# Whole-width convolution matmuls and a mix that writes the output layout directly

## The chip, the cores and the metric

One core of a Trainium2 chip runs the whole kernel. The metric is device time in microseconds of one execution, the median of several. A smaller number is better.

## The reference, cut to what matters

The input x is (4, 64, 32, 32) in float32. A deformable 3x3 convolution with batch norm and SiLU is added to it; then, on the tokens t of 64 channels, a spectral block. The second part is where the change lies:

```python
t = _to_tokens(x)                              # (4, 1024 or less per branch, 64)
u = _ln_t(t)
# for each of 16 filters k: causal convolution of u with phi[:, k],
# once plain and once with alternating signs, then a 64x64 matrix for each
out = einsum('btkd,k,kde->bte', U_plus, sigma**0.25, M_phi_plus)
out = out + einsum('btkd,k,kde->bte', U_minus, sigma**0.25, M_phi_minus)
out = out + sum_i shift(u, i) @ M_u[i]         # i = 0, 1, 2
# four branches, each on the first T // (1, 2, 4, 8) positions, weighted and summed
t = t + out
```

The reference takes `T = x.shape[1]` of the tokens; the four branches differ only in their matrices and in where they end, so the kernel adds the matrices once for each of four segments of positions.

## The kernel before, in words

Positions are split by parity: a plain and a sign-alternating convolution become one convolution of the even inputs and one of the odd ones. In the code `src` is the parity of the input, `p` that of the output, `b2` one of two batches that are worked on together, and C = 64, P = 128.

**Passes.** The spectral part runs in eight passes n = 0 to 7. A pass is one pair of batches (bp = n // 4) and one block of 2 x 128 positions (j = n % 4). In a pass k goes over the 16 filters. TensorE does, for each k:

- `convolve(k)` (L853): for both b2, for each earlier block j2 = 0 to j, three terms (u_hi with the filter's high half, u_hi with its low half, u_lo with the high half; all 16 bit) and two parities src. Each is a matmul with 64 weight columns (the channels) and 2 x 128 filter columns. The two parities write to the lower and the upper 64 partitions of one PSUM bank (`conv_ps[b2]`). A k has 12 (j + 1) of these matmuls.
- `mix(k - 1)` (L865): the 64x64 matrices in float32 on the copied products `u_conv` of the filter before. It sums over 128 partitions (both src) into `acc_ps[n % 2]`, columns 0 to 255. The program makes two instructions of each float32 matmul. In the profile 128*64 ahead of the form is rows * columns of the weights.

ScalarE copies `conv_ps[b2]` to `u_conv`, times a scale (L632, `copy_products`), one instruction of 128x256 for each b2. TensorE waits for that copy (`conv_copied`) before it writes the bank again.

**The output.** Before, `mix` puts output parity p on partitions C*p and the batches side by side in columns, while the residual (L875, a matmul of x_tok with a permutation) and the three shifts of M_u (L885) write the other way, batches on partitions and parities in columns, to columns 256 to 511 of the bank. So at the end of a pass ScalarE copies the mixed half to SBUF (`mixed`, L664), and `turn_pass` (L829), put into the next pass behind k = 1, adds it to the other half with four float32 matmuls with slices of the identity. `store_pass` then copies to `o_sb` (L640) and issues the output DMA (L643) on ScalarE's queue. For the last pass both stand at the end.

**Guests.** Into each pass n up to 6 the work for the two token rows r = 2n + 2 and 2n + 3 of the next pass is put by hand (`HOSTED_AT`): `turn_values` (L791, L792) at k = 3 and 11, `convolve_values` (L801) at 4 and 12, `turn_convolved` (L807) at 5 and 13, `turn_tokens` (L812) at 10 and 15, each behind `mix(k - 1)`. ScalarE has the matching copies (L598, L599, L603, L608, L613). Between turn_convolved and turn_tokens VectorE does the activation and the layer norm (L451 to L474); VectorE also weighs the gathered corners (L439 to L443), which GpSimd fetches by 288 indirect DMAs (L264). VectorE works in a fixed order, and `weigh` of the next rows stands ahead of `finish` of the second row.

All order on an engine is the order of the program; between engines there are semaphores only. Other lines that the text uses: L698 repeats a matmul at the start to keep TensorE busy, L745 turns offsets back.

## Time and profile before

| | |
|---|---|
| median of 3 executions | 519.24 us (517.77 to 521.41) |
| the profiled execution | 525.1 us, span 522.9 us |
| TensorE matmul busy | 420.3 us (80%), 5596 instructions |
| VectorE, GpSimd, ScalarE busy | 311.0, 290.1, 176.7 us |
| granted TensorE clock, mean of the span | 0.889 of 2.4 GHz |
| L853, u_hi and u_lo | 2560 and 1280 matmuls, 275 and 274 ns each |
| L865 | 640 instructions, 349 ns mean |

The duration of a matmul is longer than its distance to the next one, since matmuls are pipelined: durations of one line can't be added up. Where a text below speaks of a slot, it means the distance from the start of one matmul (or of one pair that starts together) to the next. The profile counts busy time once where instructions overlap. The chain of waits goes back from the last instruction to what released each one.

### The profile page before, as it was taken

What the parts mean: (1) busy time and instruction counts of PE and PEld (TensorE: products, weight loads), DVE (VectorE), ACT (ScalarE), POOL (GpSimd) and SP (SyncE); (2) the same over time, 40 slices, a digit from 0 to 9 for tenths busy, and PEclk for the clock granted to TensorE, in tenths of its full rate; (3) what the DMA queues carried; (4) which work ended last, traced back from release to release, by engine and by line L of the source; (5) the groups of instructions that cost most, each with busy time, mean ns of one, the idle gap of its engine ahead of it and who ended that gap; (6) DMA issues with size and microseconds to landing.
All of it is one profiled execution on the core that took longest, in us unless ns stands there. A gap on an engine that the chain in (4) does not pass through costs nothing.

```text
span 522.9 us, 13102 instructions
## 1 busy us (share of the span) xinstructions
PE 420.3 (80%) x5596; PEld 347.7 (66%) x5596; DVE 311.0 (59%) x755; ACT 176.7 (34%) x413; POOL 290.1 (55%) x295
## 2 busy tenths in 40 slices
PE   4838834229675995899989999966999799989997
PEld 3414523128563884688869998755787499869996
DVE  4989756686949477649490655887848826140000
ACT  3113411104530553244413333543355144423322
POOL 2005777777777777777777776377777740000000
PEclk9967975557976999799979999998799799989999
DMA  5958989733333333333333333133433330000000
GB/s 142 188 162 254 299 234 341 223 100 102 103 101 102 112 102 102 102 113 102 109 105 112 109 94 104 51 106 97 114 108 96 109 84 1 3 1 13 1 3 11
DMA packets 46550, 57.75 MB, mean 110 GB/s; under 512 B 16554, under 2 KB 36914, under 8 KB 46493
## 3 DMA queue, kind: packets, MB, share of 16 engines
q0 software_dynamic: 13824, 37.77, 24.8%
q1 hardware_dynamic: 25781, 16.70, 11.5%
q10 hardware_dynamic: 6888, 2.46, 2.5%
q8 instruction: 44, 0.72, 0.6%
q14 instruction: 13, 0.11, 0.1%
HBM read 54.59 MB, written 6.78 MB: 117 GB/s over the span
## 4 chain that ended last, share of the span: by engine, by line
PE 49%; POOL 22%; DVE 11%; issue 9%; DMA 4%; SPq 2%; ACT 1%; ACTq 0%; POOLq 0%
PE bank L853 31%; POOL G L264 22%; PE bank L865 7%; PE bank L885 3%; PE bank L801 2%; PE bank L791 2%; DMA corner_table<-padded 2%; DVE sil L452 1%; PE bank L875 1%; PE bank L812 1%; DMA off_bias<-in_L_conv_mask_b_dram 1%; DMA padded<-n_uT 1%; SPq L224 1%; SPq L228 1%; DVE st L284 1%
## 5 line engine op out<-in xcount | busy, mean ns | idle before, releaser
L264 POOL DMA_INDIRECT G<-corner_table,idx x288 | 287.4, 998 | 135.5 <-issue 86.6
L853 PE MATMUL bank<-filt,u_hi 128*64 128x256 f16 x2560 | 223.4, 275 | 0.6 <-ACT u_conv L632 0.5
L853 PE MATMUL bank<-filt,u_lo 128*64 128x256 f16 x1280 | 179.8, 274 | 0.0
L632 ACT ACTIVATE u_conv<-bank,f_scale 128x256 f32<-128x256 f32 x256 | 117.6, 474 | 157.7 <-PE bank L853 156.0
L853 PEld LDWEIGHTS bank<-filt,u_hi 128*64 128x64 f16 x2560 | 139.4, 109 | 21.4 <-issue 7.7
L439 DVE TENSOR_TENSOR G<-G,bank 128x2304 f32<-128x2304 f32 x32 | 81.6, 2551 | 38.2 <-DMA G<-corner_table,idx 37.9
L865 PE MATMUL bank<-u_conv,mixw 128*64 128x256 f32 (+1 forms) x640 | 80.6, 349 | 0.2 <-issue 0.2
L853 PEld LDWEIGHTS bank<-filt,u_lo 128*64 128x64 f16 x1280 | 74.0, 110 | 0.8
L812 PE MATMUL bank<-ident_swap,u_tok 128*128 128x128 f32 x32 | 10.0, 402 | 49.8 <-DVE u_lo L474 49.8
L440 DVE TENSOR_TENSOR G<-G 128x1152 f32<-128x1152 f32 x32 | 43.5, 1358 | 1.1
L812 PEld LDWEIGHTS bank<-ident_swap,u_tok 128*128 128x128 f32 x32 | 6.2, 241 | 55.6 <-DVE u_lo L474 53.7
L865 PEld LDWEIGHTS bank<-u_conv,mixw 128*64 128x64 f32 x640 | 40.4, 140 | 2.0 <-issue 1.7
L443 DVE TENSOR_TENSOR V<-G 128x576 f32<-128x576 f32 x32 | 24.4, 761 | 26.5 <-PE bank L792 25.6
L791 PE MATMUL bank<-ident_swap,V 128*128 128x128 f32 x128 | 23.0, 315 | 20.4 <-issue 12.4
L451 DVE TENSOR_SCALAR expo<-expo 128x128 f32<-128x128 f32 x16 | 3.6, 227 | 55.0 <-ACT expo L608 55.0
L791 PEld LDWEIGHTS bank<-ident_swap,V 128*128 128x128 f32 x128 | 17.0, 162 | 25.6 <-issue 25.4
L598 ACT COPY vT<-bank 128x512 f32<-128x512 f32 x32 | 17.2, 589 | 43.6 <-PE bank L792 43.6
L801 PE MATMUL bank<-vT,w_main 128*64 128x128 f32 (+1 forms) x320 | 23.2, 297 | 3.6 <-ACT vT L599 3.6
L801 PEld LDWEIGHTS bank<-vT,w_main 128*64 128x64 f32 (+1 forms) x320 | 20.7, 152 | 6.5 <-issue 4.9
L613 ACT COPY n_uT<-bank 128x128 f32<-128x128 f32 x16 | 4.3, 267 | 58.0 <-PE bank L812 58.0
L885 PE MATMUL bank<-n_uT,mu 64*64 64x256 f32 (+1 forms) x120 | 19.6, 489 | 0.0
L764 PE MATMUL bank<-filt,w_diag 64*128 64x512 f32 x32 | 10.0, 670 | 10.3 <-DVE w_diag L390 10.3
(155 smaller groups left out, 340.1 us busy)
## 6 DMA issues: line engine op xcount, KB each, us to landing
filt<-filter_rows SPq DMA_DIRECT2D x16, 514.0 KB, 9.7
G<-corner_table,idx POOLq DMA_INDIRECT x288
corner_table<-padded SPq DMA_DIRECT2D x8, 544.5 KB
mixw<-in_x_dram SPq DMA_DIRECT2D x2, 512.0 KB, 6.2
filt<-in_L_ffn_M_phi_plus_dram SPq DMA_DIRECT2D x8, 128.0 KB, 5.7
filt<-n_L_ffn_M_phi_minus_dram ACTq DMA_DIRECT2D x8, 128.0 KB, 5.9
padded<-n_uT SPq DMA_DIRECT2D x16, 64.0 KB
out_dram<-o_sb ACTq DMA_DIRECT2D x8, 128.0 KB, 1.7
```

The costliest lines, as they stand in the source:

```text
L264: pool.indirect_dma_start(G[:, k, tap, :], None, table[bp], bass.IndirectOffsetOnAxis(ap=idx[:, q % 2, k, tap:tap + 1], axis=0)).then_inc( ...
L439: link(dve.tensor_tensor(g, g, w, ALU.mult))
L440: link(dve.tensor_tensor(G[:, k, :, 0:2 * C], G[:, k, :, 0:2 * C], G[:, k, :, 2 * C:4 * C], ALU.add))
L443: dve.tensor_tensor(V[:, b2].rearrange("s (t c) -> s t c", c=C), G[:, k, :, 0:C], G[:, k, :, C:2 * C], ALU.add).then_inc(v_ready[b2], 1)
L598: act.copy(vT[:, b2, 0:4, :], val_ps[b2][:].rearrange("k (m s) -> k m s", m=4))
L632: act.activation(u_conv[:, k % 2, b2], conv_ps[b2][:, 0:2 * P].rearrange("c (p a) -> c p a", p=2), ACT.Copy, scale=f_scale[:, k:k + 1]).th ...
L791: pe.transpose(val_ps[b2][:, P * m:P * m + P], V[:, b2, P * m:P * m + P], ident)
L801: last = pe.matmul(y_chan_ps[C * b2:C * b2 + C, :], w_main[0:rows, m, :], vT[0:rows, b2, m, :], start=(m == 0), stop=(m == 4))
L812: pe.matmul(tok_ps[r // 2 % 2], u_tok[:], swap, start=True, stop=True).then_inc(u_turned, 1)
L853: last = pe.matmul(conv_ps[b2][C * src:C * src + C, 0:2 * P].rearrange("c (p a) -> c p a", p=2), u[:, NJ * bp + j2, b2, src], h, start=(j2 ...
L865: last = pe.matmul(acc[C * p:C * p + C, 0:2 * P].rearrange("e (b a) -> e b a", b=2)[:, :, a0:a1], mixw[:, s, p, C * k:C * k + C], u_conv[: ...
L885: pe.matmul(acc[half, 2 * P:4 * P].rearrange("e (p a) -> e p a", p=2)[:, :, a0:a1], mu[half, s, lag, :], u, start=False, stop=False, skip_ ...
```

## The change

Four things are done together:

- For j > 0 a convolution matmul takes both output parities' channels at once: 128 weight columns (src, channel) and 2 x 129 filter columns, one column more on each side. The even and the odd input need filters one column apart, so both find their columns in the 129. Matmuls per k: 6 (j + 1) instead of 12 (j + 1). For j = 0 it is as before.
- For j > 0 `copy_products` copies each src half by itself (64 partitions, other columns for each): two instructions for each b2.
- `mix` writes batches to partitions and parities to columns, with one matmul for each (p, b2) of 128 columns (64 for j = 0), instead of one for each p of 256 (128). It writes where L875 and L885 write, now columns 0 to 255.
- `mixed`, `turn_pass` and two semaphores are dropped. The copy to `o_sb` and the output DMA stand at the end of the pass.

```diff
--- before.py
+++ after.py
@@ -33,6 +33,7 @@
 SEGS = [(0, HALF // 8), (HALF // 8, HALF // 4), (HALF // 4, HALF // 2), (HALF // 2, HALF)]
 RSQRT_SEED = float(0x5F3759DF)
 TAP_HALVES = (range(0, 5), range(5, 9))
+NCOL = P + 1
 WARM_UP = 9
 
 
@@ -111,7 +112,6 @@
         mu = sb("mu", [P, 4, 3, C])
         u_conv = sb("u_conv", [P, 2, 2, 2, P])
         o_sb = sb("o_sb", [P, 2, 2 * P])
-        mixed = sb("mixed", [P, 2, P])
 
         filt = sb("filt", [P, K * 2 * HLEN])
         filt_h = filt[:].bitcast(F16).rearrange("s (k p h c) -> s k p h c", k=K, p=2, h=2)
@@ -173,7 +173,7 @@
         filt_loaded = [sem(f"filt_loaded{k}") for k in range(K)]
         conv_done = [sem(f"conv_done{i}") for i in range(2)]
         conv_copied = [sem(f"conv_copied{i}") for i in range(2)]
-        pass_mixed, mixed_copied, pass_turned = sem("pass_mixed"), sem("mixed_copied"), sem("pass_turned")
+        pass_mixed = sem("pass_mixed")
         out_copied, out_stored = sem("out_copied"), [sem(f"out_stored{i}") for i in range(2)]
         dve_step = sem("dve_step")
 
@@ -629,25 +629,22 @@
 
                 for b2 in range(2):
                     act.wait_ge(conv_done[b2], K * n + k + 1)
-                    act.activation(u_conv[:, k % 2, b2], conv_ps[b2][:, 0:2 * P].rearrange("c (p a) -> c p a", p=2), ACT.Copy,
-                                   scale=f_scale[:, k:k + 1]).then_inc(conv_copied[b2], 1)
-
-            def store_pass(n):
-
-                act.wait_ge(pass_turned, n + 1)
-                if n >= 2:
-                    act.wait_ge(out_stored[n % 2], 16 * (n // 2))
-                act.copy(o_sb[:, n % 2, :].rearrange("e (a p) -> e p a", p=2),
-                         acc_ps[n % 2][:, 2 * P:4 * P].rearrange("e (p a) -> e p a", p=2)).then_inc(out_copied, 1)
-                act.wait_ge(out_copied, n + 1)
-                act.dma_start(ap(out, (n // NJ) * 2 * C * T + 2 * P * (n % NJ), [[T, P], [1, 2 * P]]),
-                              o_sb[:, n % 2, :]).then_inc(out_stored[n % 2], 16)
+                    if n % NJ == 0:
+                        act.activation(u_conv[:, k % 2, b2], conv_ps[b2][:, 0:2 * P].rearrange("c (p a) -> c p a", p=2), ACT.Copy,
+                                       scale=f_scale[:, k:k + 1]).then_inc(conv_copied[b2], 1)
+                        continue
+                    for src in range(2):
+                        half = slice(C * src, C * src + C)
+                        c = conv_ps[b2][half, :]
+
+                        first, stride = ((1, NCOL), (NCOL, 1 - NCOL))[src]
+                        c = bass.AP(c.tensor, c.offset + first, [c.ap[0], [stride, 2], [1, P]])
+                        last = act.activation(u_conv[half, k % 2, b2], c, ACT.Copy, scale=f_scale[half, k:k + 1])
+                    last.then_inc(conv_copied[b2], 1)
 
             for n in range(NQ):
                 for k in range(K):
                     copy_products(n, k)
-                    if n and k == 1:
-                        store_pass(n - 1)
                     if n == NQ - 1:
                         continue
                     for p, (values_at, y_at, turn_at, tokens_at) in enumerate(HOSTED_AT):
@@ -661,8 +658,13 @@
                         if k == tokens_at:
                             copy_tokens(r)
                 act.wait_ge(pass_mixed, n + 1)
-                act.copy(mixed[:], acc_ps[n % 2][:, 0:2 * P].rearrange("e (b a) -> e b a", b=2)).then_inc(mixed_copied, 1)
-            store_pass(NQ - 1)
+                if n >= 2:
+                    act.wait_ge(out_stored[n % 2], 16 * (n // 2))
+                act.copy(o_sb[:, n % 2, :].rearrange("e (a p) -> e p a", p=2),
+                         acc_ps[n % 2][:, 0:2 * P].rearrange("e (p a) -> e p a", p=2)).then_inc(out_copied, 1)
+                act.wait_ge(out_copied, n + 1)
+                act.dma_start(ap(out, (n // NJ) * 2 * C * T + 2 * P * (n % NJ), [[T, P], [1, 2 * P]]),
+                              o_sb[:, n % 2, :]).then_inc(out_stored[n % 2], 16)
             for stored in out_stored:
                 act.wait_ge(stored, 16 * NQ // 2)
 
@@ -820,16 +822,6 @@
                 turn_convolved(r)
                 turn_tokens(r)
 
-            def turn_pass(n):
-
-                pe.wait_ge(mixed_copied, n + 1)
-                for p in range(2):
-                    half = slice(C * p, C * p + C)
-                    for b2 in range(2):
-                        last = pe.matmul(acc_ps[n % 2][C * b2:C * b2 + C, 2 * P + P * p:3 * P + P * p], ident[:, half],
-                                         mixed[:, b2, :], start=False, stop=False, skip_group_check=True)
-                last.then_inc(pass_turned, 1)
-
             for n in range(NQ):
                 bp, j = divmod(n, NJ)
                 seg0, nseg = unit_ranges(j)
@@ -844,15 +836,23 @@
                         pe.wait_ge(filt_loaded[k], 16)
                     for b2 in range(2):
                         pe.wait_ge(conv_copied[b2], START + K * n + k)
-                        for j2 in range(j + 1):
-                            lag = P * (j - j2)
+                        if j == 0:
+
                             for e, (u, part) in enumerate(((u_hi, 0), (u_hi, 1), (u_lo, 0))):
                                 for src in range(2):
-                                    h = filt_h[:, k, src, part, lag + 2 - src:lag + 2 - src + P]
+                                    h = filt_h[:, k, src, part, 2 - src:2 - src + P]
                                     h = bass.AP(h.tensor, h.offset, [h.ap[0], [(1, -1)[src] * 2 * HLEN + src, 2], [1, P]])
                                     last = pe.matmul(conv_ps[b2][C * src:C * src + C, 0:2 * P].rearrange("c (p a) -> c p a", p=2),
-                                                     u[:, NJ * bp + j2, b2, src], h,
-                                                     start=(j2 == 0 and e == 0), stop=(j2 == j and e == 2))
+                                                     u[:, NJ * bp, b2, src], h, start=(e == 0), stop=(e == 2))
+                            last.then_inc(conv_done[b2], 1)
+                            continue
+                        for j2 in range(j + 1):
+                            c0 = 1 + P * (j - j2)
+                            for e, (u, part) in enumerate(((u_hi, 0), (u_hi, 1), (u_lo, 0))):
+                                h = filt_h[:, k, :, part, c0:c0 + NCOL]
+                                last = pe.matmul(conv_ps[b2][:, 0:2 * NCOL].rearrange("c (t a) -> c t a", t=2),
+                                                 u[:, NJ * bp + j2, b2].rearrange("s p c -> s (p c)"), h,
+                                                 start=(j2 == 0 and e == 0), stop=(j2 == j and e == 2))
                         last.then_inc(conv_done[b2], 1)
 
                 def mix(k):
@@ -862,9 +862,10 @@
                     pe.sem_inc(pe_marks, 1)
                     for s, a0, a1 in ranges:
                         for p in range(2):
-                            last = pe.matmul(acc[C * p:C * p + C, 0:2 * P].rearrange("e (b a) -> e b a", b=2)[:, :, a0:a1],
-                                             mixw[:, s, p, C * k:C * k + C], u_conv[:, k % 2, :, p, a0:a1],
-                                             start=False, stop=False, skip_group_check=True)
+                            for b2 in range(2):
+                                last = pe.matmul(acc[C * b2:C * b2 + C, P * p + a0:P * p + a1], mixw[:, s, p, C * k:C * k + C],
+                                                 u_conv[:, k % 2, b2, p, a0:a1], start=False, stop=False,
+                                                 skip_group_check=True)
                     return last
 
                 if n >= 2:
@@ -872,7 +873,7 @@
                 pe.wait_ge(u_copied, START + 2 * n + 2)
 
                 for p in range(2):
-                    pe.matmul(acc[:, 2 * P + P * p:3 * P + P * p], x_tok[:, n, p].rearrange("s b c -> s (b c)"), swap,
+                    pe.matmul(acc[:, P * p:P * p + P], x_tok[:, n, p].rearrange("s b c -> s (b c)"), swap,
                               start=p == 0, stop=False, skip_group_check=True)
 
                 for lag in range(3):
@@ -882,15 +883,13 @@
                             half = slice(C * b2, C * b2 + C)
                             u = uT[half, src, bp, 1 + P * j + shift + a0:1 + P * j + shift + a1]
                             u = bass.AP(u.tensor, u.offset, [u.ap[0], [(src1 - src) * BP * (1 + HALF) + shift1 - shift, 2], u.ap[-1]])
-                            pe.matmul(acc[half, 2 * P:4 * P].rearrange("e (p a) -> e p a", p=2)[:, :, a0:a1], mu[half, s, lag, :], u,
+                            pe.matmul(acc[half, 0:2 * P].rearrange("e (p a) -> e p a", p=2)[:, :, a0:a1], mu[half, s, lag, :], u,
                                       start=False, stop=False, skip_group_check=True)
 
                 for k in range(K):
                     convolve(k)
                     if k:
                         mix(k - 1)
-                    if n and k == 1:
-                        turn_pass(n - 1)
                     if n == NQ - 1:
                         continue
                     for p, (values_at, y_at, turn_at, tokens_at) in enumerate(HOSTED_AT):
@@ -904,7 +903,6 @@
                         if k == tokens_at:
                             turn_tokens(r)
                 mix(K - 1).then_inc(pass_mixed, 1)
-            turn_pass(NQ - 1)
 
 
 def unit_ranges(j):
```

## Rows read from the trace of the kernel before

**Rows 1.** The page: granted clock in 40 slices, and the chain that ended last.

```profile
...
PEclk9967975557976999799979999998799799989999
...
PE 49%; POOL 22%; DVE 11%; issue 9%; DMA 4%; SPq 2%; ACT 1%; ACTq 0%; POOLq 0%
...
```

**Rows 2.** Sums by stretch: length, busy time and (records) of each engine, granted clock.

```profile
...
212.40:265.10 52.70, 50.45 (x733) 43.29 (x731) 33.59 (x76) 20.04 (x46) 40.20 (x42) 0.95 0.37 106
265.10:327.10 62.00, 61.19 (x925) 54.01 (x923) 32.26 (x76) 20.25 (x46) 45.76 (x47) 0.96 0.37 105
...
465.60:519.80 54.20, 53.56 (x862) 49.08 (x862) 0.00 (x0) 16.32 (x35) 0.00 (x0) 0.98 0.02 5
...
```

**Rows 3.** Chain of waits, 190 to 216 us: start, length, what.

```profile
...
196.34 2.75 DMA G<-corner_table,idx
...
204.03 0.96 DVE sil L452
...
210.64 0.79 PE bank L812 x2
...
```

**Rows 4.** Timeline: start, length, engine, work, [idle before it <- who ended that].

```profile
...
199.92 0.28 ACT L608 ACTIVATE expo<-bank 128x128 f32<-128x128 f32 x1 [0.21 <-PE bank L807]
...
326.07 0.38 PE L812 MATMUL bank<-ident_swap,u_tok 128*128 128x128 f32 x1 [0.81 <-DVE u_lo L474]
...
352.12 0.45 PE L791 MATMUL bank<-ident_swap,V 128*128 128x128 f32 x1 [2.99 <-issue]
...
397.45 0.42 PE L791 MATMUL bank<-ident_swap,V 128*128 128x128 f32 x2 [0.72 <-issue]
...
```

**Rows 5.** Chain of waits, 226 to 256 us (pass 2).

```profile
...
233.34 2.11 PE bank L853 x36
235.45 0.43 PE bank L865 x4
235.88 1.99 PE bank L853 x36
...
248.52 0.59 PE bank L791 x4
249.11 0.11 PE bank L792
249.22 0.44 PE bank L791 x4
...
```

**Rows 6.** Chain of waits, 318 to 336 us (end of pass 3, start of pass 4).

```profile
...
326.56 0.58 PE bank L865 x4
...
331.16 0.44 PE bank L865 x8
...
```

**Rows 7.** Chain of waits, 374 to 420 us (pass 5).

```profile
...
375.33 0.44 PE bank L829 x8
...
389.17 1.32 PE bank L853 x24
...
```

**Rows 8.** Timeline of TensorE, two groups whose weights are 128 columns wide.

```profile
...
12.49 1.46 PE L698 MATMUL bank<-ident_swap 128*128 128x384 f32 x4
...
69.76 0.72 PE L745 MATMUL bank<-ident_swap,filt 128*128 128x64 f32 x5
...
```

**Rows 9.** Timeline of ScalarE, 380.5 to 382.3 us.

```profile
...
380.57 1.07 ACT L598 COPY vT<-bank 128x512 f32<-128x512 f32 x2 [1.19 <-PE bank L792]
381.53 0.37 ACT L599 COPY vT<-bank 64x256 f32<-64x256 f32 x1
381.79 0.83 ACT L632 ACTIVATE u_conv<-bank,f_scale 128x256 f32<-128x256 f32 x2
```

**Rows 10.** Timeline, the end of the last pass.

```profile
...
518.49 0.44 PE L865 MATMUL bank<-u_conv,mixw 128*64 128x256 f32 x2 [0.18 <-issue]
...
519.18 0.37 ACT L664 COPY mixed<-bank 128x256 f32<-128x256 f32 x1 [0.79 <-PE bank L865]
...
520.31 0.38 ACT L640 COPY o_sb<-bank 128x256 f32<-128x256 f32 x1 [0.76 <-PE bank L829]
...
```

## The prediction

> **What bounds the kernel now.** I read the page first. The chain that ended last is half TensorE and a fifth GpSimd [rows 1], so two stretches have two different limits. Then I cut the span at the starts of the eight passes (n = 0 to 7; a start is the first L875) and summed each engine. From pass 2 on TensorE is busy 50.45 of 52.70 us, 61.19 of 62.00, and in the last pass 53.56 of 54.20 [rows 2]. What ends passes 0 and 1 is read from the chain: at 196.34 it is a gather that lands, then VectorE's work on it, then the activation of the second row of pass 1, which begins its reciprocal at 204.03, and its tokens at 210.64 [rows 3]. ScalarE had that row's exponential done at 199.92 + 0.28 = 200.20, so TensorE could have been 3.6 us later in pass 1 without moving anything (VectorE's first step on it starts 0.26 before 204.03) [rows 3, 4]. Hence what TensorE gains or loses before 212.4 us costs nothing up to 3.6 us, and what it gains or loses after that counts, less what its waits absorb. Those waits come at the end of a pass, where turn_tokens at k = 15 waits for the normalised row (0.81 us in pass 3, which is the shortest of passes 1 to 6; passes 2 and 6 have over 2), and before turn_values (2.99 in pass 4, 0.72 in pass 5) [rows 4].
>
> **Convolutions, j > 0: half the matmuls, the same time.** In pass 5 one k (two batches, 24 matmuls of 64 weight columns) takes 1.32 us; in pass 2, 36 take 1.99 [rows 5, 7]. That is 0.055 us each, while 256 columns at 2.4 GHz need 0.107. So the two column halves already stream side by side, a pair per 0.110 us. The change has one 128-wide matmul of 258 columns for each pair: 258/2.4 = 0.1075, plus the few ns that every matmul shows. It saves about 0.5 ns a slot if the weights load unseen. Four L698 with 128-wide weights and 2 x 384 columns take 1.46 us; with 0.49 of that for the last one's length, the distance is 0.32, equal to 768 columns at 2.4 GHz, so a 128-wide load hides there. L791, 128-wide and 128 columns, runs four in 0.44 with new weights each [rows 5]. The other end is L745, five in 0.72 with only 2 x 64 columns to stream: less 0.27 for the last one's length, 0.112 us a slot, which can only be the load [rows 8]. Passes 2, 3, 5, 6 and 7 have 1536 slots: between -0.8 and +2.3 us. I take -0.8 (16-bit weights, with L791 the nearest row).
>
> **Convolve to mix and back: a new price.** Before, convolve (128*64) and mix (128*64) follow each other without a gap: mix is 0.43 for 2 x 0.2135 of streaming, turn_pass after mix is 0.44 for four slots, and the convolution behind the mix takes its plain 1.99 [rows 5, 7]. Wherever TensorE crosses to a 128*128 piece and back it pays: the convolution of 36 behind an L807 takes 2.11 instead of 1.99 (+0.12); four L791 behind a mix take 0.59 instead of 0.44 (+0.15) [rows 5]; the mix behind the 128*128 L812 takes 0.58 instead of 0.43 (+0.15) [rows 6]. After the change every convolution with j > 0 is 128*128 and every mix is still 128*64, so each k crosses twice: 0.15 into the mix and 0.12 to 0.15 back, 0.28 in sum. A bound from below is 0 (L792, written 128*64, follows L791 with no gap [rows 5]); I take the 0.28, because the mix writes both halves of the partitions as L865 does at 326.56. At k = 3, 5, 10, 11 and 13 a 128*128 guest (turn_values, turn_convolved, turn_tokens) stands behind the mix: there two crossings were paid before, and the return now costs nothing, so the net is +0.03. At k = 4 and 12 the guest is 128*64 and the k is plain.
> The rows show the price; the Trainium skill (TensorEngine Tiling (Array Packing), Key Properties) has the reason: changing the tiling mode, not merely the tile, drains the engine. By that rule all 0.28 is paid; by the gapless L791 to L792 nothing would be. The crossings of rows 5 and 6 agree with the rule but for that one.
>
> In passes 2, 3 and 6 the path runs to turn_convolved at k = 13. Up to there stand eight plain k (8 x 0.28 = 2.24), four with guests (0.12) and one entry to a mix (0.15): +2.5. Behind it stand 0.3 more, inside the wait for the tokens. Removed: turn_pass at k = 1, 0.44 [rows 7]. Mix with eight instructions of 128 columns instead of four of 256: 0.44 against 0.43 [rows 6, 7], +0.1 over the pass. Convolution slots -0.1. Net +2.05 each, **+6.1** for three passes.
>
> **Pass 5** has waits. To turn_convolved at k = 5: 3 x 0.28 + 0.03 + 0.15 - 0.44 = +0.6, which moves VectorE's chain as well. Then four plain k and the rest to turn_values, +1.2, of which the 0.72 wait swallows part: +0.45. From there to k = 13: +0.3. **+1.4.**
>
> **Pass 4 (j = 0)** keeps its convolution and its mode. It loses turn_pass (-0.44). Its mix becomes 16 instructions of 64 columns. Four slots take 0.44 now [rows 6]; eight slots are 0.44 if only columns count and 0.90 if each costs L745's 0.112 [rows 8]. I take 0.5, five times before turn_convolved at k = 5, and as much again in its second part: +0.4, up to +2.3. **0.**
>
> **Pass 7** has no guests and no wait: 14 x 0.28 = 3.9, -0.44, +0.15 mix, -0.2 slots. Last mix: it waited 0.18 for ScalarE's copy already, and that copy is now two pieces, +0.37 (below), behind which the entry into the mix at k = 15 hides. End: the output copied at 520.31 can start at 519.18, where the mixed copy stood: -1.13 [rows 10]. **+2.7.**
>
> **ScalarE.** For j > 0 copy_products has four instructions a k instead of two, on 64 partitions. Fewer partitions are not cheaper: 64x256 takes 0.37 [rows 9] and 128x256 takes 0.37 [rows 10]. Back to back, two products take 0.83, so 0.37 is the pitch and each batch is copied 0.37 later; the four need 1.47 us of a k that takes 1.75 on TensorE in passes 1 and 5 [rows 7, 9]. One batch's loop there: convolve 0.66, copies 0.83, and 0.26 to hand over (the mixed copy starts at 519.18, a mix of 0.43 after 518.49 and 0.26 more [rows 10]), 1.75; the new k lasts 2.0. It is hidden. If that cover went (guests: the value copies hold it for 1.2 us [rows 9], so ScalarE is behind for a k), it costs up to 0.5 a guest, some 2 us over passes 1 and 5. The copy and DMA issue that move from k = 1 to the pass's end stand before copy_products(n+1, 0), and TensorE has L875, L885 and a whole convolution to do meanwhile; nobody waits but the next copies. out_copied is waited for a pass later. The output DMA goes out on ScalarE's queue as before, about a k earlier in the order. SP and POOL queues pass nothing new.
>
> **Sum:** 6.1 + 1.4 + 0 + 2.7 = +10.2 us. Pass 1 gets later by 1.9 - 0.44 and is inside its 3.6. The profiled execution took 525.1 us (span 522.9, 2.2 around it), 5.9 over the median of 519.24; it becomes 535.3. The median becomes **529.4 us**. Own range: 4.5 less if only the start of each crossing counts (0.19 a pair, 47 pairs on the path), up to 7 more from weight loads, pass 4 and ScalarE: 525 to 536.
>
> **Rivals.**
> 1. The drain isn't paid, as between L791 and L792 [rows 5]. Then the 47 pairs and the extra entries (13.2 + 0.9) fall out, and turn_pass and the end are left: 519.24 - 4 = 515 us, not slower. For it speaks one gapless crossing, against it the three kinds of rows 5 and 6 that pay. This decides the sign: under 0.07 us a pair the kernel is no slower. 12%.
> 2. The clock. TensorE's clock is granted at half speed at some starts of passes, behind the waits for the tokens: digits 5 and 6 of the PEclk row [rows 1]; passes 2 and 3 have 0.95 and 0.96 [rows 2]. A mean of 0.95 over 52.7 us is 5.3 us at 1.2 GHz, of which half, 2.6, is lost. Shorter waits (by 0.3) could keep two passes at 2.4 GHz: 524 us, 5%. The new gaps could add two such stretches: 535 us, 6%.
> 3. The 128-wide loads are not hidden. The Trainium skill (TensorE: Matmul & The Clock Gate, The mechanism) says that a load overlaps a running matmul only where the row groups differ; here they are the same 128 rows. In rows: a load is at most L745's 0.112; if half of that stood behind each slot, 0.055 on 1536 slots is 84 us, and the time 603 to 613. L698 and L791 speak against it [rows 5, 8]. 3%.
> 4. ScalarE becomes the bound of passes 1 and 5: +2, 531 us. For it: 1.47 of copies plus guests; against: the longer k. 8%.
>
> **Numbers.** Forecast 66%. A measurement of this kernel tells about 1% from no change. Below 514.0 lies only a part of rival 1 with rival 2: 5%. 514.0 to 524.4: the rest of rival 1 and rival 2's better side, 13%. Above: 82%. The range leaves rival 3 and half of rival 1 out: 519.5 to 536.5.
>
> **What would show it.** L853 in forms 128*128 128x258, some 0.110 apart in a k; behind each mix a first block longer by 0.12 to 0.15, and each mix 0.58 instead of 0.43; a k of 2.03 us in pass 5, 2.70 in pass 2, 3.35 in passes 3 and 7; pass 2 at about 54.8, pass 7 about 2.7 longer; the start of pass 2 within a microsecond of 212.4. A mix of 0.43 right behind a 128*128 convolution makes the forecast wrong; so does a slot of 0.16.

## The result and the profile after

The changed kernel takes **533.12 us** (median of 10, 530.12 to 535.54) against 519.03 for the kernel before beside it (517.23 to 523.58): ratio 1.0257, 95% interval 1.0223 to 1.0291. It is slower, as forecast; 529.4 was forecast from 519.24, +10.2, and by the ratio it is +13.3 us. The profiled execution took 534.07, span 531.9. The ratio is of medians; the profiles are single executions.

The page, with the lines of [rows 1] again:

```profile
...
PEclk9968975558986998899989999987999899989999
...
PE 56%; POOL 15%; DVE 12%; issue 7%; DMA 4%; ACT 2%; SPq 2%; POOLq 0%
...
```

Then the passes (the columns as in [rows 2]; passes 2, 3, 4, 5 and 7 of the changed kernel, then passes 4, 5 and 7 of the kernel before):

```profile
...
211.90:266.60 54.70, 52.70 (x501) 40.37 (x499) 32.24 (x76) 34.65 (x77) 41.90 (x43) 0.97 0.36 103
266.60:330.30 63.70, 63.16 (x597) 49.64 (x595) 32.97 (x76) 34.65 (x77) 44.52 (x45) 0.97 0.34 98
330.30:369.90 39.60, 29.98 (x545) 26.72 (x543) 33.54 (x76) 17.87 (x45) 25.91 (x26) 0.90 0.30 86
369.90:416.50 46.60, 42.30 (x405) 30.43 (x403) 32.46 (x76) 34.66 (x77) 35.75 (x36) 0.97 0.36 104
...
471.00:531.90 60.90, 57.67 (x530) 44.03 (x528) 0.00 (x0) 30.74 (x66) 0.00 (x0) 0.97 0.02 5
...
```

```profile
...
327.10:367.70 40.60, 30.34 (x425) 25.48 (x423) 33.74 (x76) 18.28 (x46) 26.59 (x27) 0.93 0.30 87
367.70:413.00 45.30, 40.74 (x541) 32.85 (x539) 33.34 (x76) 19.83 (x46) 34.62 (x36) 0.91 0.37 106
...
465.60:522.90 57.30, 54.02 (x866) 49.30 (x864) 0.00 (x0) 16.71 (x36) 0.00 (x0) 0.98 0.02 7
...
```

Pass 2 takes 54.7 us instead of 52.7 and pass 3 63.7 instead of 62.0 [rows 2]. Pass 4 (330.3 to 369.9) is a microsecond shorter than before, and pass 7, taken to the end of the span, 60.9. Before, pass 7 to the end of the span at 522.9 was 57.3, so that is +3.6. The granted clock has to be read with them: it is 0.97 in passes 2 and 3, where it was 0.95 and 0.96 [rows 2]. At 0.95, 52.7 us held 5.3 us at 1.2 GHz, at 0.97, 54.7 hold 3.3. Half of that time is lost, so the changed kernel's execution was luckier by a microsecond in pass 2. In pass 5 the clock hides more: 46.6 us against 45.3 is +1.3, but the mean clock is 0.97 against 0.91. TensorE was busy for 6.5 us at 1.2 GHz in that pass before, and for 2.5 after; the 4 us less are worth some 2, so at an equal clock pass 5 is about 3.3 us longer (an estimate from these rows). So the difference of the two spans (+9.0) understates the change.

The chain of waits in pass 2, against [rows 5]:

```profile
...
233.96 2.01 PE bank L853 x18
235.98 0.59 PE bank L866 x8
236.56 2.12 PE bank L853 x18
238.68 0.59 PE bank L866 x8
...
```

Eighteen matmuls of 258 columns take 2.12 us behind a mix, where 36 of 256 took 1.99, and the mix takes 0.59, where it took 0.43. The block at 233.96 stands behind an L809 (the old L807), which is 128*128 itself: it takes 2.01, where the block behind L807 took 2.11. The crossing has changed place: it is paid by whoever comes behind the other form. A plain k is 2.71 us.

### The profile page after: what moved, and what is told of

It reads as the page before. It is cut to its first block, busy times and chain, and to the rows that moved or that the text cites. A ratio compares the mean times of both kernels' runs of the same rounds, so it can differ in the third digit from the quotient of the medians.

```text
span 531.9 us, 10982 instructions
## 1 busy us (share of the span) xinstructions
PE 434.6 (82%) x4444; PEld 330.3 (62%) x4444; DVE 311.3 (59%) x755; ACT 263.4 (50%) x597; POOL 292.4 (55%) x295
## 4 chain that ended last, share of the span: by engine, by line
PE 56%; POOL 15%; DVE 12%; issue 7%; DMA 4%; ACT 2%; SPq 2%; POOLq 0%
PE bank L853 34%; POOL G L264 15%; PE bank L866 10%; PE bank L886 3%; PE bank L803 3%; PE bank L793 2%; ACT u_conv L642 2%; DVE sil L452 1%; DMA corner_table<-padded 1%; PE bank L814 1%; PE bank L876 1%; PE bank L845 1%; DMA off_bias<-in_L_conv_mask_b_dram 1%; SPq L228 1%; DVE st L285 1%
## 5 line engine op out<-in xcount | busy, mean ns | idle before, releaser
L642 ACT ACTIVATE u_conv<-bank,f_scale 64x256 f32<-64x256 f32 x384 | 179.9, 468 | 94.6 <-PE bank L853 88.4
L853 PE MATMUL bank<-filt,u_hi 128*128 128x258 f16 x1152 | 199.4, 274 | 1.2 <-ACT u_conv L642 0.7
L853 PE MATMUL bank<-filt,u_lo 128*128 128x258 f16 x576 | 157.0, 273 | 0.0
L853 PEld LDWEIGHTS bank<-filt,u_hi 128*128 128x128 f16 x1152 | 104.0, 96 | 35.0 <-issue 12.3
L866 PE MATMUL bank<-u_conv,mixw 128*64 128x128 f32 (+1 forms) x1280 | 85.4, 264 | 0.5 <-issue 0.5
L866 PEld LDWEIGHTS bank<-u_conv,mixw 128*64 128x64 f32 x1280 | 60.9, 140 | 21.3 <-issue 20.7
L853 PEld LDWEIGHTS bank<-filt,u_lo 128*128 128x128 f16 x576 | 55.1, 96 | 9.5
L633 ACT ACTIVATE u_conv<-bank,f_scale 128x256 f32<-128x256 f32 x64 | 26.9, 470 | 13.7 <-PE bank L845 13.1
L845 PE MATMUL bank<-filt,u_hi 128*64 128x256 f16 x256 | 25.4, 289 | 0.3 <-ACT u_conv L633 0.2
```

What stands on the lines that cost most here:

```text
L633: act.activation(u_conv[:, k % 2, b2], conv_ps[b2][:, 0:2 * P].rearrange("c (p a) -> c p a", p=2), ACT.Copy, scale=f_scale[:, k:k + 1]).th ...
L642: last = act.activation(u_conv[half, k % 2, b2], c, ACT.Copy, scale=f_scale[half, k:k + 1])
L845: last = pe.matmul(conv_ps[b2][C * src:C * src + C, 0:2 * P].rearrange("c (p a) -> c p a", p=2), u[:, NJ * bp, b2, src], h, start=(e == 0) ...
L853: last = pe.matmul(conv_ps[b2][:, 0:2 * NCOL].rearrange("c (t a) -> c t a", t=2), u[:, NJ * bp + j2, b2].rearrange("s p c -> s (p c)"), h, ...
L866: last = pe.matmul(acc[C * b2:C * b2 + C, P * p + a0:P * p + a1], mixw[:, s, p, C * k:C * k + C], u_conv[:, k % 2, b2, p, a0:a1], start=Fa ...
```

## The experiments

Each ran beside the kernel before on the same chip; a ratio is to that kernel, with its 95% interval in brackets. Theory D is the prediction's: TensorE pays 0.27 to 0.28 us a k for going from 128*64 to 128*128 and back. The rivals are that the loss comes from the new mix and the moved output copy (M), from ScalarE's copies (S), or from the slots of the 128-wide matmuls.

**1. The old convolution with the new mix and output** (of the changed kernel, convolve and copy_products are put back):

```diff
-                                last = pe.matmul(conv_ps[b2][:, 0:2 * NCOL].rearrange("c (t a) -> c t a", t=2),
-                                                 u[:, NJ * bp + j2, b2].rearrange("s p c -> s (p c)"), h,
+                                    last = pe.matmul(conv_ps[b2][C * src:C * src + C, 0:2 * P].rearrange("c (p a) -> c p a", p=2),
+                                                     u[:, NJ * bp + j2, b2, src], h,
...
```

> The convolution matmuls and the copies are those of the kernel before; the mix layout, the dropped turn_pass and the copy at the end of the pass are those of the changed one. Theory D (the loss is the crossing between 128*128 and 128*64, 0.27 us a k): no crossing is added, so turn_pass (-0.44 in each of passes 2 to 7) and the end (-1.1) are saved, less some 0.02 us a k for the mix: 4 us under the kernel before, ratio 0.992. Rival M (a good part of the loss comes from the mix with twice the instructions, or from the output copy that moved to the pass's end): at or above the kernel before, ratio 1.00 to 1.01, and gaps ahead of L866-like mixes or at the pass starts.

Measured: 514.73 us, ratio 0.9878 (0.9838 to 0.9919), so 6.3 us under the kernel before (4 were expected, a ratio of 0.992, just outside the interval). Chain of waits of pass 2 (L835 is the convolution, L848 the mix, L804 turn_tokens):

```profile
...
237.00 1.99 PE bank L835 x36
238.98 0.43 PE bank L848 x8
...
244.27 0.42 PE bank L804 x2
244.69 2.11 PE bank L835 x36
...
```

The mix is 0.43 to 0.44 with twice the instructions, and the block of 36 is 1.99 again, 2.11 only behind turn_tokens. Rival M falls: the new layout costs nothing and is the half of the change that gains. This version beats both kernels.

**2. The new convolution, with its two-piece copies, and the old mix, turn_pass and output:**

```diff
-                        last = pe.matmul(conv_ps[b2][C * src:C * src + C, 0:2 * P]...
+                        last = pe.matmul(conv_ps[b2][:, 0:2 * NCOL]...
```

> The 128-wide convolution and the two-piece copies alone; mix, turn_pass and output as before. Theory D: all crossings are paid (mix 0.58 us behind a 128*128 convolution instead of 0.43, convolution 0.12 longer), and nothing is saved: 13.3 + 4 = 17 us over the kernel before, ratio 1.033. Rival M: the loss is mostly gone with the new mix, ratio under 1.02.

Measured: 538.5 us, ratio 1.035 (1.0312 to 1.0388), +18.2 us. With experiment 1's -6.3 the sum is +11.9, and the changed kernel's +13.3 is within the intervals of it. The mix with its old four instructions pays as much (L872 is the convolution, L884 the mix):

```profile
...
237.82 2.12 PE bank L872 x18
239.94 0.58 PE bank L884 x4
...
```

0.58 for a mix of 0.43, 2.12 for a convolution of 1.99. This half of the change holds the crossings, the slots and ScalarE's pieces together; experiment 5 takes them apart.

**3. Fewer crossings.** The mixes of two filters stand together:

```diff
-        u_conv = sb("u_conv", [P, 2, 2, 2, P])
+        u_conv = sb("u_conv", [P, 4, 2, 2, P])
...
-                    if k:
+                    if k and k % 2 == 0:
+                        mix(k - 2)
+                        mix(k - 1)
+                    if k == K - 1:
                         mix(k - 1)
```

> The changed kernel, but the mixes of two filters stand together behind every second convolution (u_conv has four slots instead of two), and mix(14) stays behind convolve(15): 8 places with crossings in a pass instead of 15. Theory D: 7 x 0.27 = 1.9 us less in pass 7, about 2 less in each of passes 2, 3 and 6 (6 crossing pairs fewer and one mix moved past turn_convolved at k = 13), little in pass 5, where the four copies of 0.48 us (1.93 a k) become the bound: 8 us under the changed kernel, 525 us, ratio 1.011. Rival S (ScalarE's four copies set the pace in all passes): no gain over the changed kernel, ratio 1.026, with waits of L853 for u_conv.

Measured: 528.63 us, ratio 1.0163 (1.0124 to 1.0202), 4.9 us under the changed kernel's ratio; 8 were expected. Pass 7, whose plain blocks don't wait for ScalarE, is D's: a pair of k takes 5.47 + 1.02 = 6.49 instead of 2 x 3.38, so one crossing pair of 0.27 is gone.

```profile
...
510.41 5.47 PE bank L853 x48
515.87 1.02 PE bank L866 x16
...
```

Seven such pairs are 1.9 us. The pass is 57.5 us to the end of the span instead of 60.9; the rest fits the granted clock, 1.00 against 0.97, which is worth up to 1.8 us. In pass 2 a pair of k is 5.36 us (239.43 + 1.02 - 235.09) against 2 x 2.71: only 0.06 is gained. Without a mix between them the second convolution takes 2.18 instead of about 2.0; the weight loads of L853 waited 14.9 us for ScalarE's copies in this run, 36 times, where the changed kernel has 6.5 and 22:

```profile
...
235.09 2.12 PE bank L853 x18
...
237.24 2.18 PE bank L853 x18
239.43 1.02 PE bank L866 x16
...
```

Passes 2 and 6 gained 0.7 and 0.9 us in all, where about 2 were expected; pass 3 gained 3.0, but again at a clock of 1.00 against 0.97. Pass 5 gained nothing, and its chain says why (L642 is ScalarE's copy):

```profile
...
390.12 1.02 PE bank L866 x16
391.14 0.79 PE bank L853 x6
391.95 0.47 ACT u_conv L642
...
393.41 0.48 ACT u_conv L642
393.94 0.84 PE bank L853 x6
...
```

The two mixes take 1.02 in one block and the next convolution half 0.79. Then four copies, 0.49 us apart, stand on the chain before TensorE goes on at 393.94. So the runs agree with D's price where ScalarE has room, and where it has not, its copies take most of what pairing saves.

**4. Twice the crossings.** A small 128*128 matmul in the middle of each mix:

```diff
                         for p in range(2):
+                            if p and j:
+                                pe.matmul(acc[:, 3 * P:3 * P + 32], u_hi[:, NJ * bp, 0].rearrange("s p c -> s (p c)"),
+                                          filt_h[:, k, 0, 0, 0:32], start=False, stop=False, skip_group_check=True)
                             for b2 in range(2):
```

> The changed kernel with one more 128*128 matmul of 32 columns (into columns that nobody reads) in the middle of each mix with j > 0, so that each k crosses four times instead of two. Theory D: 0.27 for the two crossings and some 0.05 for the matmul, 0.32 a k; 13 of them count in each of passes 2, 3 and 6 (4.2 us each), some 3 us in pass 5, 4.8 in pass 7: 20 us over the changed kernel, ratio 1.065. Rival (the 0.15 and 0.12 come from the change of operands or type, not of the 128*128 and 128*64 forms): the matmul costs its slot alone, 0.06 x 64 = 4 us, ratio 1.033.

Measured: 556.82 us, ratio 1.0677 (1.0629 to 1.0725), 22 us over the changed kernel (20 expected, 4 by the rival). In the chain of pass 2 L869 is the halves of the mix, L866 the new matmul:

```profile
...
246.52 0.37 PE bank L869 x4
246.89 0.12 PE bank L866
247.01 0.37 PE bank L869 x4
247.38 2.12 PE bank L853 x18
...
```

Two halves of 0.22 have become 0.37 each, and the small matmul between is 0.12, of which most is its own crossing: 0.86 instead of 0.59, +0.27 a k. Over the 64 k that were counted on the path (13 in each of passes 2, 3 and 6, 16 in pass 7 and 9 in pass 5) that is 17 us; in the profiles passes 2 to 7 are 19.6 us longer together. Pass 1 took 51.1 us instead of 47.6, so its slack was used up. Pass 2 starts at 217.6 us instead of 211.9; the 2.2 us of this that are not pass 1's lie in stretches that the edit leaves as they were.

**5. One copy for each batch in the changed kernel:**

```diff
-                    for src in range(2):
...
-                        last = act.activation(u_conv[half, k % 2, b2], c, ACT.Copy, scale=f_scale[half, k:k + 1])
-                    last.then_inc(conv_copied[b2], 1)
+                    act.activation(u_conv[:, k % 2, b2], conv_ps[b2][:, 0:2 * P].rearrange("c (p a) -> c p a", p=2), ACT.Copy,
+                                   scale=f_scale[:, k:k + 1]).then_inc(conv_copied[b2], 1)
```

> The changed kernel with one copy of 128x256 for each batch in all passes, as in the kernel before, so that for j > 0 the products are read one column off (the sums are the wrong columns, the work is the same). ScalarE's share of the loss: in the changed kernel the pieces of one batch start 0.48 us apart, every second convolution of pass 5 waits 0.15 for them, and the exponential behind turn_convolved stands behind the copies. Theory D with a small share of ScalarE: pass 5 is 1 to 1.5 us shorter, the end 0.3 to 0.4, the rest the same: 1.5 to 2 us under the changed kernel, ratio 1.022. Rival S (ScalarE is the main cause): 6 us or more under it, ratio under 1.014.

Measured: 528.39 us, ratio 1.0143 (1.0106 to 1.018). Against the changed kernel's 1.0257 that is 5.9 us, against its second measurement (number 11) 5.4: more than the 1.5 to 2 expected (a ratio of 1.022 lies outside the interval), and at the edge of what rival S asked for (6 us or more, under 1.014). ScalarE's pieces cost some 5 us, which is some two fifths of the changed kernel's loss. They are not the larger part, as the rest shows. What is left of the loss over experiment 1, which differs from this one by the convolution alone, is 1.0143 - 0.9878 = 0.0265, **13.8 us: the crossings and the slots** (by the two intervals, 2.9 us either way). Pass 5 here, where the blocks of two plain k are the same (L843 convolution, L856 mix):

```profile
...
389.00 1.45 PE bank L843 x12
390.45 0.59 PE bank L856 x8
391.04 1.45 PE bank L843 x12
...
```

**6. 256 columns instead of 258:**

```diff
-NCOL = P + 1
+NCOL = P
...
-                        first, stride = ((1, NCOL), (NCOL, 1 - NCOL))[src]
+                        first, stride = ((0, NCOL), (NCOL, -NCOL))[src]
```

> The changed kernel with 2 x 128 columns in a convolution matmul instead of 2 x 129 (the odd parity's outputs take the wrong filter column). Distance of two L853: 0.112 us in the changed kernel, 0.1105 for the pairs before. If the columns set it: 0.111 or less, 0.8 ns a slot, about 1.3 us for 1536 slots. If the load of 128 weight columns sets it (as L745's 0.112): still 0.112 and no change of the time.

Measured: 533.22 us, ratio 1.0234 (1.0191 to 1.0277). The times can't tell the two expectations apart, since the 1.3 us between them are less than the interval; the blocks can. Pass 7, 24 slots in a block:

```profile
...
507.27 2.79 PE bank L853 x24
510.06 0.59 PE bank L866 x8
...
```

2.79 is also the changed kernel's block (below). So two columns more cost nothing. With 0.12 for the crossing, (2.79 - 0.12) / 24 = 0.1113 us a slot, set by something else. That it is the weight load is not shown, only that it isn't the columns.

**7. The copy in two pieces of 128 partitions, in the kernel before:**

```diff
+                    for p in range(2):
+                        last = act.activation(u_conv[:, k % 2, b2, p], conv_ps[b2][:, P * p:P * p + P], ACT.Copy,
+                                              scale=f_scale[:, k:k + 1])
```

> The kernel before, with each batch's products copied in two instructions of 128 partitions x 128 columns instead of one of 128x256. It asks why the pieces of the changed kernel start 0.48 us apart, a whole length and more, when L632 starts 0.37 behind another of 0.47. If the cause is that both pieces have 64 partitions: here the distance is about 0.26, a length of 0.37 less 0.11. If the cause is that both pieces read one bank: 0.37 or more.

One execution, 523.98 us; its time is not used. Timeline of ScalarE:

```profile
...
240.64 0.63 ACT L633 ACTIVATE u_conv<-bank,f_scale 128x128 f32<-128x128 f32 x2 [0.80 <-PE bank L855]
...
```

Two pieces in 0.63 with a length of 0.365 each: 0.27 apart. Reading one bank twice is not what keeps copies apart.

**8. The old convolution, the new mix, paired** (experiments 1 and 3 together, same diffs):

> The convolution and copies before, the new mix and output, and the mixes of two filters together behind every second convolution (four slots of u_conv). No crossing is saved by pairing here but those of guests at odd k, which now follow a convolution: the number stays the same. What moves is one mix (0.44 us) from ahead of turn_convolved at k = 13 to behind it, where the wait for the tokens hides it: 0.4 us in each of passes 2, 3, 5 and 6, 1.6 us under the kernel with the old convolution and the new mix, ratio 0.985. Rival: j = 0 and j = 1 get new waits for the copies and it is no faster than that kernel (0.988).

Measured: 514.42 us, ratio 0.9876 (0.9837 to 0.9914). It is experiment 1's ratio (0.9878); the 0.4 us a pass that moving one mix should have given (0.0025 to 0.003 in sum) can't be told in these intervals. In the two profiles passes 2, 5 and 6 are 0.3 to 0.4 us shorter than in experiment 1's, which agrees with it.

**9. The copy in halves, in the kernel before:**

```diff
+                    for src in range(2):
+                        half = slice(C * src, C * src + C)
+                        last = act.activation(u_conv[half, k % 2, b2], conv_ps[b2][half, 0:2 * P].rearrange("c (p a) -> c p a", p=2),
+                                              ACT.Copy, scale=f_scale[half, k:k + 1])
```

> The kernel before, with each batch's products copied in two pieces of 64 partitions x 256 columns (all passes), the same columns as before. It measures the pieces by themselves, without crossings. If two halves can't overlap whatever their columns are: 0.48 us apart, 1.93 us of copies a k. In passes 1 and 5 a k takes 1.76 on TensorE and in passes 0 and 4 1.1, so ScalarE is the bound there: pass 5 some 3 us longer, pass 4 up to 13 us, passes 2, 3, 6 and 7 up to 0.5 each. If the halves overlap like other copies (0.37 apart): 1.5 us a k, pass 5 unchanged, pass 4 up to 6 us longer.

Measured: 530.31 us, ratio 1.0176 (1.0136 to 1.0217), +9.2 us. The halves are 0.48 apart here too, with the old columns. Pass 4 is 4.1 us longer (44.7 against 40.6, at a clock of 0.99 against 0.93), pass 5 1.0 (46.3 against 45.3, at 0.94 against 0.91), where up to 13 and some 3 were expected. The times alone don't decide between the two expectations; the distance of the pieces does. In pass 4 the copies (L634) now make 49% of the chain, where before much of it ran over VectorE; how much of the 13 those waits took is not measured. TensorE's weight loads now wait for the copies:

```profile
...
PEld bank L856 <- ACT u_conv L634: 31.7, 65, 1.1
...
```

(us in total, times, longest). In the kernel before this row was 1.6 us, 5 times.

**10. Quarters, in the order low, low, high, high, in the kernel before:**

```diff
+                    for src in range(2):
+                        half = slice(C * src, C * src + C)
+                        for p in range(2):
+                            last = act.activation(u_conv[half, k % 2, b2, p], conv_ps[b2][half, P * p:P * p + P], ACT.Copy,
```

> The kernel before, each batch copied in four pieces of 64 partitions x 128 columns, in the order low, low, high, high. 128x128 pieces start 0.27 apart. If 64 partitions as such forbid the overlap: all four are 0.37 apart. If only the change from the lower to the upper half (and back) does: low to low and high to high 0.27, low to high 0.37.

One execution, 564.26 us. Eight pieces back to back:

```profile
...
320.49 2.57 ACT L635 ACTIVATE u_conv<-bank,f_scale 64x128 f32<-64x128 f32 x8 [0.51 <-PE bank L857]
...
```

Eight in 2.57, each 0.356 long. If all overlapped as in experiment 7, it would be 7 x 0.27 + 0.36 = 2.25; if none did, 7 x 0.37 + 0.36 = 2.95. In the trace the four neighbours in one half start 0.27 apart, the two changes of half within a batch take 0.36, and the one between the batches, with a wait of its own in it, 0.43: 4 x 0.266 + 2 x 0.362 + 0.430 and 0.349 for the last one's length are 2.57. It is the change between the lower and the upper 64 partitions that costs the overlap, not the 64 partitions.

**11. The changed kernel again:**

> The changed kernel as it is, on the chip and beside the runs of the others of this call: ratio 1.026 again, and block lengths in the trace as in its first profile (24 convolution matmuls behind a mix 2.79 us, a mix 0.59). It gives a second profile, to tell what differs from one execution to the next (the granted clock) from what the change does.

Measured: 533.15 us, ratio 1.0246 (1.021 to 1.0283). The blocks are those of the first profile, the span is 527.4 in this execution: passes 2 to 7 are each within 0.5 us of the first profile, and what is less lies ahead of pass 2, whose first L876 stands at 206.7 instead of 211.9, with 11 us of pass 0 at 1.2 GHz instead of 17. Pass 5 is 47.1 us here at a clock of 0.93, where it was 46.6 at 0.97.

## Why the prediction was right, and where it was off

**Convolutions, j > 0.** Right in the main: half the matmuls bring no time, since the pairs already ran side by side. The slot was taken 0.5 ns shorter than before and is 0.7 ns longer (0.1113 against 0.1105, the 1.99 us of a plain block in pass 2 over its 18 pairs): +1.1 us over 1536 slots instead of -0.8. It is inside the bounds, at neither end.

**Crossings.** The price was right: mix 0.59 (0.44 and 0.15), convolution +0.12; experiments 2 and 4 give the same per k, and experiment 5 less experiment 1 gives 13.8 us, where the prediction's crossings come to some 13 and the slots to 1. The wide weights did not raise the way back above 0.12. In pass 7 the k was forecast at 3.35 and is 3.38. The Trainium skill's reason (TensorEngine Tiling (Array Packing), Key Properties: a change of mode drains the engine) agrees with every crossing that the change added: no mix of 0.43 stands behind a 128*128 convolution. One change of form does not agree with it: the convolution behind an L794, which is 128*64, pays nothing (1.34 us for 12 slots at 402.27 below). Rival 1 is out.

**ScalarE: the step that failed.** "Back to back, two products take 0.83, so 0.37 is the pitch ... It is hidden." The row was of two instructions on 128 partitions. The pieces are on opposite halves and start 0.48 apart:

```profile
...
237.71 1.95 ACT L642 ACTIVATE u_conv<-bank,f_scale 64x256 f32<-64x256 f32 x4 [0.75 <-PE bank L853]
240.42 0.95 ACT L642 ACTIVATE u_conv<-bank,f_scale 64x256 f32<-64x256 f32 x2 [0.75 <-PE bank L853]
```

Two pieces take 0.95 (0.83 was taken), four 1.95. The sum's own condition then fails: a k of four copies is 1.95 us on ScalarE and not 1.47, and with a convolution half and the handing over in the loop, every second k of pass 5 waits:

```profile
...
393.87 0.59 PE bank L866 x8
394.45 1.60 PE bank L853 x12
396.06 0.59 PE bank L866 x8
396.64 1.45 PE bank L853 x12
...
402.16 0.11 PE bank L794
402.27 1.34 PE bank L853 x12
...
407.56 0.47 ACT u_conv L642
...
408.06 0.28 ACT expo L608
...
```

The blocks are 1.45 and 1.60 by turns (one block waits 0.15). At k = 13 the chain leaves TensorE altogether: the exponential (L608) stands behind four copies, at 408.06. Its turn_convolved began at 407.26:

```profile
...
407.26 0.33 PE L809 MATMUL bank<-ident_swap,y_chan 128*128 128x128 f32 x1
```

In experiment 5 the exponential starts 0.37 us after turn_convolved does, here 0.80, so 0.43 us are lost in the wait for the copies. The waits view shows the same. The kernel before and the changed one:

```profile
...
PEld bank L853 <- ACT u_conv L632: 1.6, 5, 0.5
...
```

```profile
...
PEld bank L853 <- ACT u_conv L642: 6.5, 22, 0.7
...
```

These are waits of weight loads, not all of which reach the matmuls. With one copy for each batch (experiment 5) it is 0.4 us, 2 times. The prediction knew of up to 2 us if the cover went (rival 4), and gave it 8%; so this rival came true beside the forecast. It had put passes 2, 3 and 6 at nothing and the last mix at 0.37. Experiment 5 says some 5, with an interval of about 2.5 either way; of these the profiles show 1 to 2 in pass 5 and 0.3 to 0.4 in each of passes 2, 6 and 7, once half of the time at 1.2 GHz is taken off each; the rest is not located.

**Passes.** Pass 5 was forecast at +1.4 and shows +1.3, but that agreement is luck: at an equal clock it is some 3.3, of which experiment 5 gives 1 to 2 to the copies. The start of pass 2 stood at 211.9 (within a microsecond of 212.4, as said), so pass 1's loss was inside its slack, and in experiment 4, with 3.5 us more in pass 1, the slack no longer covered it. Pass 4 was forecast at 0 and gained 1.0: its mix takes 0.46 us, not 0.5, and the old o_sb copy at k = 1 had held ScalarE up (0.41 for the copy and 0.34 for the DMA issue stood on the chain), which was not counted. The end of pass 7:

```profile
...
524.64 2.79 PE bank L853 x24
527.42 0.59 PE bank L866 x8
528.01 0.50 issue
528.51 0.67 PE bank L866 x8
...
529.21 0.38 ACT o_sb L663
```

The last mix waits 0.50 instead of 0.18 [rows 10], and the output copy follows it at once: forecast +0.37 and -1.13. Experiment 1, without the new convolution, has 56.3 us for pass 7, so the loss of this pass is convolution, crossings and this wait.

**Turn_pass and the new mix.** Forecast at about -3 us in sum, experiment 1 has -6.3 (4.2 to 8.4). In passes with j > 0 the new layout's lengths, k for k, are as forecast. About 1 us of the extra is pass 4 (39.7 us against 40.6), where the o_sb copy left the chain. The granted clock of the executions of experiment 1 is 0.894 to 0.910, that of the kernel before beside them 0.892 to 0.901; the means differ by 0.005, which over 520 us is 5 us fewer at half speed, or 2.6 us saved. That would fill the rest, but why its clock was higher is not shown.

So the sum that was forecast, +10.2, became +13.3: crossings as forecast, +2 from the slots, about +5 from ScalarE's pieces, and about -3 from a mix and output that gained more than was counted. That these give 14 and not 13.3 is within the intervals. That the total came within 3 us is in part luck: 7 us of loss that the sum lacked were met by 3 of gain that it lacked too.

## What to carry to other kernels

Count a TensorE change in slots, not in instructions: two 64-column matmuls on the two column halves run side by side, and one full-width matmul in their place saves nothing. Then look at what stands next to it: each change between matmuls split over both column halves and a full-width one costs 0.12 to 0.15 us here, so it seems best to convert both of two alternating pieces or neither (a full-width mix was not tried). A copy split over the partition halves is more than twice the price, since the halves don't overlap; where a layout forces the split, see whether ScalarE still has room in the shortest filter step k. And a change of several parts should be timed in parts: here one half of it gains 1.2% and the other loses 3.5%.

## What the runs showed of the hardware

- ScalarE's instructions overlap by about 0.1 us where they use the same partitions (0.37 apart at a length of 0.47; 0.27 at 0.365), and not at all where one is on partitions 0 to 63 and the next on 64 to 127 (0.48 apart at 0.468). This was unexpected. The Trainium skill (ScalarE: Activation LUTs, What ACT_TABLE_LOAD costs) gives an overlap of about 93 ns for instructions back to back; the rows on the same partitions agree with it, and those that change the half do not.
- A 16-bit load of 128 weight columns takes 96 ns in the records of the changed kernel, one of 64 columns on half the array took 108 to 109 before. The loads run beside the matmuls: 96 ns and the 107 that 256 columns need would be 0.203 us one after the other, and the slot is 0.111. What sets the slot above 0.107 is open. By the Trainium skill (TensorE: Matmul & The Clock Gate, The mechanism) a load overlaps a running matmul only with other row groups; here load and matmul are on the same 128 rows and overlap, so the measurement decides against it.
- Going from a float32 matmul to a 16-bit one costs nothing by itself: behind an L809, 128*128 like itself, the convolution of pass 2 takes 2.01 us for 18 slots. Nor does every change of form cost: behind an L794 (128*64) the 128*128 convolution of pass 5 takes 1.34 for 12 slots (402.27 in the chain above). L794 writes one half of the partitions, the mix both; whether that is what sets them apart is not shown.
